# Output layer moved from a stage of its own into the last diffusion step

### Which function is being tuned?

```python
# L0 (GNN layer): h = relu(layernorm(x)); gated messages per edge, summed per node, two-layer update
h = jnp.maximum(_layernorm(x, axis=-1), 0.0)
x = x + gnn(h, edge_index, edge_attr_64, ...)
# L1 (diffusion layer), on the same 3125 nodes and 53125 edges
h = jnp.maximum(_layernorm(x, axis=-1), 0.0)
y = jax.nn.silu(h @ W_in.T + b_in)
out, term = y, y
for i in range(1, 7):
    term = segment_sum(term[src], dst) * inv_deg[:, None] / i
    out = out + term
x = x + (out @ W_out.T + b_out)      # the output layer, 256 to 256
```

### What does the change do?

`diffusion` takes the output layer in. In the last step, after the 25 products of tile n, TensorE transposes tile n-1 of `acc` and multiplies tile n-2, already turned and copied by ScalarE, with the output weights; VectorE adds the product of tile n-2 to `x1` into `result`, which lies in the space of a term that is no longer read. Six parcels of five (at the end four and one) tiles are stored as they become ready. The weights and the bias are loaded when `diffusion` begins, and GpSimd adds the bias, copied to all partitions, to all rows of `x1` in one operation. The bias products are gone. Transposes and products use the two PSUM banks of the counts. `gathered_diffusion` has an output layer of its own inside its condition, by chunks as before, and ends the kernel.

```diff
--- before.py
+++ after.py
@@ -1085,7 +1085,7 @@
             dve.wait_ge(low_ready, NP)
 
 
-def diffusion(nc, t):
+def diffusion(nc, t, Wout, bout, out):
 
 
     with ExitStack() as ctx:
@@ -1105,6 +1105,15 @@
         fullest = sb("fullest", [128, 4], FP32)
         ps = [ctx.enter_context(nc.psum_tensor(f"ps_term{i}", [128, 512], FP32)) for i in range(SL)]
         ps_count = [ctx.enter_context(nc.psum_tensor(f"ps_count{i}", [128, 512], FP32)) for i in range(2)]
+        result = term[0].bitcast(FP32)
+        bo_all = sb("bo_all", [128, D], FP32)
+        dT = hot_part[:, :, :, :].rearrange("p r c j -> p (r c j)")[:, 0:8 * P].bitcast(FP32).rearrange("p (s m c) -> p s m c", s=2, m=2)
+        w_out, x1_ready, turned3, copied3, out_done, result_ready, stored = (
+            sem("r_" + n) for n in ("w_out", "x1_ready", "turned", "copied", "out_done", "result_ready", "stored"))
+        psD = ps_count[0][:, :].rearrange("p (s m c) -> p s m c", s=2, m=2)
+        psO = ps_count[1][:, :].rearrange("p (s d) -> p s d", s=2)
+        LAST = (NSTEPS - 1) * NT
+        PARCELS = ((0, 5), (5, 10), (10, 15), (15, 20), (20, 24), (24, NT))
         names = ["product", "low_ready", "val_ready", "high_ready", "rest_ready", "term_ready", "acc_ready",
                  "made", "hot_ready", "window_done", "taken", "full_set", "full_all", "crowd_set", "chain"]
         (product, low_ready, val_ready, high_ready, rest_ready, term_ready, acc_ready,
@@ -1116,7 +1125,7 @@
 
         def later(eng, do):
 
-            for i in range(1, NSTEPS):
+            for i in range(1, NSTEPS - 1):
                 at = i * NT
                 for n in range(SL):
                     do(i, Turn(0, n, SL), at)
@@ -1132,6 +1141,18 @@
             pool.memset(fullest[:, :], 0.0).then_inc(made, 1)
             pool.wait_ge(full_set, 1)
             pool.partition_all_reduce(fullest[:, 1:2], fullest[:, 0:1], 128, bass.bass_isa.ReduceOp.max).then_inc(full_all, 1)
+            pool.wait_ge(w_out, 32)
+            pool.tensor_tensor(t.x1[:, :, :], t.x1[:, :, :], bo_all[0:P, :].rearrange("p (o d) -> p o d", o=1).to_broadcast([P, NT, D]),
+                               ALU.add).then_inc(x1_ready, 1)
+
+        @block.sync
+        def _(sp):
+            sp.dma_start(t.wo[:, :, :], Wout.rearrange("(m p) n -> p m n", p=128)).then_inc(w_out, 16)
+            sp.dma_start(bo_all[:, :], bout.partition_broadcast(128)).then_inc(w_out, 16)
+            for a, b in PARCELS:
+                sp.wait_ge(result_ready, b)
+                move(sp, out.rearrange("(n p) d -> p n d", p=P)[:, a:b, :], result[:, a:b, :], stored)
+            sp.wait_ge(stored, LAND * len(PARCELS))
 
         @block.tensor
         def _(pe):
@@ -1169,9 +1190,35 @@
                             pe.wait_ge(term_ready, at + (k + 1 - NT))
                         last = spread(odd, n, k)
                     last.then_inc(product, 1)
+                    if at == LAST:
+                        turn_out(n - 1)
+                        multiply_out(n - 2)
+
+            def turn_out(n):
+                if n >= 0:
+                    pe.wait_ge(acc_ready, LAST + n + 1)
+                    if n > 0:
+                        pe.wait_ge(copied3, n)
+                    for m in range(2):
+                        last = nc.tensor.transpose(psD[:, n % 2, m, 0:P], acc[:, n, m * 128:(m + 1) * 128], t.ident[0:P, 0:P])
+                    last.then_inc(turned3, 1)
+
+            def multiply_out(n):
+                if n >= 0:
+                    if n == 0:
+                        pe.wait_ge(w_out, 32)
+                    pe.wait_ge(copied3, n + 1)
+                    if n > 0:
+                        pe.wait_ge(result_ready, n)
+                    for m in range(2):
+                        last = nc.tensor.matmul(psO[0:P, n % 2, :], dT[:, n % 2, m, :], t.wo[:, m, :], start=(m == 0), stop=(m == 1))
+                    last.then_inc(out_done, 1)
 
             for i in range(1, NSTEPS):
                 step(i % 2, i * NT)
+            turn_out(NT - 1)
+            multiply_out(NT - 2)
+            multiply_out(NT - 1)
 
         @block.scalar
         def _(act):
@@ -1212,11 +1259,18 @@
             def do(i, g, at):
                 tile = bass.ds(g.n, 1)
                 lower(i, tile, g.slot, g.n + at)
-                if i < NSTEPS - 1:
-                    upper(i, tile, g.slot, g.n + at)
-                    remainder(i, tile, g.slot, g.n + at)
+                upper(i, tile, g.slot, g.n + at)
+                remainder(i, tile, g.slot, g.n + at)
 
             later(act, do)
+            for n in range(NT + 1):
+                if n < NT:
+                    lower(NSTEPS - 1, slice(n, n + 1), n % SL, LAST + n)
+                if n > 0:
+                    act.wait_ge(turned3, n)
+                    if n > 2:
+                        act.wait_ge(out_done, n - 2)
+                    nc.scalar.activation(dT[:, (n - 1) % 2, :, :], psD[:, (n - 1) % 2, :, 0:P], ACT.Copy, scale=t.scale[:, 1:2]).then_inc(copied3, 1)
 
         @block.vector
         def _(dve):
@@ -1275,10 +1329,19 @@
                 residue(i, tile, g.slot, g.n + at)
 
             later(dve, do)
-            dve.wait_ge(acc_ready, NSTEPS * NT)
-
-
-def gathered_diffusion(nc, t, y_dram, term_dram, ids_dram):
+            for n in range(NT + 2):
+                if n < NT:
+                    value(NSTEPS - 1, slice(n, n + 1), n % SL, LAST + n)
+                    residue(NSTEPS - 1, slice(n, n + 1), n % SL, LAST + n)
+                if n == 2:
+                    dve.wait_ge(x1_ready, 1)
+                    dve.wait_ge(term_ready, LAST)
+                if n > 1:
+                    dve.wait_ge(out_done, n - 1)
+                    v.tensor_tensor(result[:, n - 2, :], t.x1[:, n - 2, :], psO[0:P, (n - 2) % 2, :], ALU.add).then_inc(result_ready, 1)
+
+
+def gathered_diffusion(nc, t, y_dram, term_dram, ids_dram, out):
 
 
     with ExitStack() as ctx:
...
@@ -1364,6 +1439,28 @@
                         last.then_inc(product, 1)
 
                     pipeline(pe, NG, 0, step)
+                pe.wait_ge(chain, NSTEPS)
+                for c in range(NCHUNK + 1):
+                    if c < NCHUNK:
+                        if c > 0:
+                            pe.wait_ge(copied, c)
+                        turn_chunk(nc, psT, acc_c[:, c, :, :], t.ident).then_inc(turned_, 1)
+                    if c > 0:
+                        pe.wait_ge(copied, c)
+                        if c > 1:
+                            pe.wait_ge(res_ready, c - 1)
+                        multiply_chunk(nc, psO, dT[:, (c - 1) % 2, :], t.wo).then_inc(out_done, 1)
...
@@ -1425,14 +1527,13 @@
             (psT[:, full, 0:(2 * CH - 4 * full) * P], out[:, full * 4 * P:2 * CH * P])]
 
 
-def multiply_chunk(nc, psO, xT, w, ones, bias_parts):
+def multiply_chunk(nc, psO, xT, w):
 
     for n in range(CH):
         to = psO[0:P, n // 2, (n % 2) * D:(n % 2 + 1) * D]
         for m in range(2):
             u = 2 * n + m
-            nc.tensor.matmul(to, xT[:, u * P:(u + 1) * P], w[:, m, :], start=(m == 0), stop=False)
-        last = nc.tensor.matmul(to, ones[0:3, 0:P], bias_parts[:, :], start=False, stop=True)
+            last = nc.tensor.matmul(to, xT[:, u * P:(u + 1) * P], w[:, m, :], start=(m == 0), stop=(m == 1))
     return last
 
 
@@ -1441,78 +1542,6 @@
     even = CH // 2
     return [(psO[0:P, 0:even, :].rearrange("p b (h d) -> p (b h) d", h=2), tiles[:, 0:2 * even, :]),
             (psO[0:P, even:even + 1, 0:D], tiles[:, 2 * even:CH, :])]
-
-
-def node_output(nc, t, Wout, bout, out):
-
...
-        @block.tensor
-        def _(pe):
-
-            for c in range(NCHUNK + 1):
-                if c < NCHUNK:
-                    if c > 0:
-                        pe.wait_ge(copied, c)
-                    turn_chunk(nc, psT, acc[:, c, :, :], t.ident).then_inc(turned_, 1)
-                if c > 0:
-                    if c == 1:
-                        pe.wait_ge(w_in, 4 * 16)
-                        pe.wait_ge(b_split, 1)
-                    pe.wait_ge(copied, c)
-                    if c > 1:
-                        pe.wait_ge(res_ready, c - 1)
-                    multiply_chunk(nc, psO, dT[:, (c - 1) % 2, :], wo, t.ones_h, bop).then_inc(out_done, 1)
...
 class Tables:
@@ -1583,12 +1612,12 @@
                 prepare(nc, t, x, src, dst, attr, in_order, h_dram, ids_dram, W1, b1, W2, b2)
             edge_messages(nc, t, h_dram, attr, in_order[2], U1, c1, U2, c2, Win, bin_)
             node_stage(nc, t, y_dram, ids_dram)
+        t.wo = keep(ctx)("wo", [128, 2, D], FP32)
         with ExitStack() as graph:
             t.counts = graph.enter_context(nc.sbuf_tensor("counts", [128, NT, CW], FP8))
             t.term.append(graph.enter_context(nc.sbuf_tensor("term1", [P, NT, 2 * D], FP16)))
-            diffusion(nc, t)
-        gathered_diffusion(nc, t, y_dram, term_dram, ids_dram)
-        node_output(nc, t, Wout, bout, out)
```

(31 more changed lines are left out.)

### Where does the old version spend its time?

The page is one execution under the profiler, slowest core; times in us unless marked ns, Lnnn a source line. Parts: engine busy times, 40 slices in busy tenths (PEclk is TensorE's granted clock), DMA queues, the critical chain, the costliest instruction groups (busy, mean ns, idle before and its releaser), DMA issues. The chain is left out here.

```text
span 1823.6 us, 31157 instructions
## 1 busy us (share of the span) xinstructions
PE 1720.7 (94%) x8958; PEld 1087.0 (60%) x8958; DVE 920.1 (50%) x1847; ACT 900.1 (49%) x1802; POOL 588.2 (32%) x524
## 2 busy tenths in 40 slices
PE   2699999999999998897899999999999999999977
PEld 1477777777777776775566654444444444444444
DVE  6377777777777778555666652222222222221111
ACT  2488888888888885455566652222222222220010
POOL 3577777777777774523000000000000000000000
PEclk8699999999999998999899999999999999999989
DMA  6444444444444442001000000000000000000002
GB/s 156 113 113 112 113 113 112 114 112 113 113 112 114 112 114 63 15 23 45 4 1 1 1 1 0 1 1 1 1 0 1 1 1 1 1 0 1 1 7 70
DMA packets 102207, 90.21 MB, mean 49 GB/s; under 512 B 72757, under 2 KB 87802, under 8 KB 102120
## 3 DMA queue, kind: packets, MB, share of 16 engines
q0 software_dynamic: 22304, 58.80, 11.3%
q1 hardware_dynamic: 78952, 29.46, 6.6%
q10 hardware_dynamic: 874, 0.95, 0.2%
HBM read 79.55 MB, written 10.03 MB: 49 GB/s over the span
## 5 line engine op out<-in xcount | busy, mean ns | idle before, releaser
L1140 PE MATMUL ps_term<-term,counts 125*128 125x512 f16 x3750 | 880.8, 382 | 0.0
L1140 PEld LDWEIGHTS ps_term<-term,counts 125*128 125x128 fp8e4 x3750 | 367.8, 98 | 444.2 <-issue 2.5
L587 POOL DMA_INDIRECT hg<-h_nodes,src_of x440 | 502.3, 1142 | 146.7 <-issue 133.5
L612 PE MATMUL psG<-w,hid 128*128 128x256 f32 x1760 | 428.2, 386 | 0.0
L612 PEld LDWEIGHTS psG<-w,hid 128*128 128x128 f32 x1760 | 317.8, 190 | 72.3 <-ACT psG L657 34.5
L1239 DVE SCALAR_TENSOR_TENSOR val<-ps_term,inv_deg,low_sum 125x256 f32<-125x256 f32 x150 | 72.5, 483 | 501.3 <-ACT low_sum L1192 501.3
L1192 ACT ACTIVATE low_sum<-ps_term,inv_deg 125x256 f32<-125x256 f32 x150 | 71.0, 473 | 392.2 <-PE ps_term L1140 392.2
L706 DVE TENSOR_TENSOR sums<-sums,psA 125x257 f32 x440 | 184.8, 420 | 47.9 <-DVE sums L706 46.5
L733 DVE SCALAR_TENSOR_TENSOR msg<-gate,hg 128x1024 f32<-128x1024 f32 x110 | 134.8, 1225 | 88.7 <-ACT gate L688 88.7
L1150 PE MATMUL ps_count<-hot_key,hot_part 128*128 128x125 f16 x625 | 168.6, 277 | 8.1 <-DVE hot_key L1231 6.9
L688 ACT ACTIVATE gate<-psG 128x512 f32<-128x512 f32 x220 | 131.2, 596 | 48.2 <-PE psG L612 48.2
(11 more groups left out here) (221 smaller groups left out, 1299.7 us busy)
## 6 DMA issues: line engine op xcount, KB each, us to landing
attr_tile<-in_edge_attr SPq DMA_DIRECT2D x440, 32.0 KB
hg<-h_nodes,src_of POOLq DMA_INDIRECT x440, 2.9
x<-in_x SPq DMA_DIRECT2D x5, 560.0 KB
h_nodes<-h SPq DMA_DIRECT2D x5, 560.0 KB
out<-x SPq DMA_DIRECT2D x5, 560.0 KB
y_nodes<-acc SPq DMA_DIRECT2D x12, 224.0 KB
u<-in_L_gnn_U SPq DMA_DIRECT2D x1, 512.0 KB
x<-in_x SPq DMA_DIRECT2D x5, 65.0 KB
```

What stands on the lines that cost most here:

```text
L587: pool.indirect_dma_start(out=hg[:, n % DEEP, j % NW, :], out_offset=None, in_=h_dram[:, :], in_offset=bass.IndirectOffsetOnAxis(ap=t.src_ ...
L612: last = nc.tensor.matmul(psG[:, j, :], hid[:, g.slot, j % 2, m, j // 2 * WIN:(j // 2 + 1) * WIN], w2[:, m, :], start=False, stop=(j % 2 = ...
L1140: return nc.tensor.matmul(ps[b % SL][:, 0:2 * D], pe_at, term[n][:, k, :], start=(k == 0), stop=(k == NT - 1))
```

### How long did it take before?

| what | value |
|---|---|
| time, median of 3 runs | 1826.84 us (1823.01 to 1829.7) |
| the profiled execution's own time | 1825.7 us |
| its span | 1823.6 us |
| TensorE busy over the span | 1720.7 us (94%) |
| VectorE, ScalarE, GpSimd busy | 920.1, 900.1, 588.2 us |
| mean granted TensorE clock | 0.97 |
| granted clock, 1740 to 1755 us | 1.00 |
| granted clock, 1765 to 1775 us | 0.50 |
| granted clock, 1785 to 1805 us | 1.00 |
| granted clock, 1805 to 1815 us | 0.66 |

### What was predicted before the run?

TensorE was taken to bound the last step: 1758.9 + 24 tiles x 1.4 = 1792.5 us, the tail to 1798.2, then store and close 4.3 and handover 5.2 to 1807.7. Forecast 1811.5 us, from 1806 to 1819.

### What happened to the run time?

Faster: a run takes 1.3% less time than it did.

| | before | after |
|---|---|---|
| time, median | 1826.84 us (1823.01 to 1829.7, 5 runs) | 1803.76 us (1791.12 to 1806.61, 5 runs) |
| ratio, 95% interval | | 0.9866 (0.9838 to 0.9894) |
| time of the profiled execution | 1825.7 us | 1791.12 us |
| its span | 1823.6 us | 1789.4 us |
| first count product (TensorE) | 871.8 us | 865.6 us |

The profiled execution of after is not the usual one: it is 12 us faster than the other four, which lie from 1803.07 to 1806.61. So the trace shows the faster form, and what separates the two has to come from other kernels' traces.

A forecast was written before the change was run, and what follows sets the result against it.

The forecast's parts named there:

- TensorE set the pace in the last step: Last diffusion step: TensorE runs without a pause to about 1758.9 us, one tile each 5.4 us.
- the inputs of transposes and products were ready a tile ahead: Output work in the last step: inputs finished a tile earlier, so no wait, only a change of operand types.
- copies and adds of ScalarE and VectorE fitted into their idle time: Last step: ScalarE and VectorE work about one microsecond per tile, so the added copies and adds fit in idle time.
- The rival: Last step: float32 work between float16 products drains TensorE, over 1 us more per tile, about 1837 us; unlikely, slower given 0.03.
- 1.4 us a tile: Last step: output work added to TensorE per tile by transposes, float32 products and type change, over 24 tiles.
- The 0.1: Last step, per tile: estimated 0.1 us for the change of operand types on TensorE.
- The 1.06: Last step, per tile: two float32 output products, 1.06 us net, drawn as 1.13.
- the tail: After the last product: accumulation 1.9 us, transposes, copy, products and adds 3.8, store and close 4.3, handover 5.2.
- the handover that came last: End of kernel: the 5.2 us handover removed before the layer returns, as the untaken gathered stage now comes last.
- GpSimd's add "fits in idle time": Diffusion: GpSimd's add of the bias and the weight loads fit in long before the last step; no cost given.

The follow-up runs named there:

- the kernel with the bias part alone: Kernel before, with GpSimd adding the bias to the carried rows during diffusion, bias products gone, output layer still its own stage: 1815.63 us, ratio 0.9934.

### Why the prediction missed

The forecast was 1811.5 us, from 1806 to 1819; the changed kernel took 1803.76 us, 23.1 less than the kernel before.

**Main cause of the outcome.** The output layer left its own stage, where TensorE waited for copies, adds, a handover and its own clock, and went between the tiles of the last step, where it waits for nothing. The moving by itself, with the bias products kept, took 19.3 us off (1826.22 to 1806.91). In the traces, the stretch from the start of the last diffusion product to the end fell from 65.1 to 13.3 us, and the steps ahead of it grew by 23.8. With the same work put behind the last product in the same block, each tile cost 1.70 us and not 1.08, the span was 14.4 us longer, and nothing was left of the gain over a separate stage without bias products; part of the 1.70 is that each product there waits for the add just before it, and a looser wait was not run. Dropping the bias products was worth 0.34 us a tile between the tiles, 25 x 0.34 = 8.5 us. Two effects of the new GpSimd add lie on top: about 7 us gained at the start of the program, and 13 us lost at a step's end in six executions of nine. 19.3 + 8.5 + 7 - 13 = 22, beside the measured 23.1.

**What held.** TensorE set the pace in the last step; the inputs of transposes and products were ready a tile ahead; copies and adds of ScalarE and VectorE fitted into their idle time. (The forecast gave ScalarE about 1 us of work a tile before the change; it was 0.47.) The trace of the changed kernel has no wait of TensorE in the 126 us from 1640 to 1766, and its granted clock is 1.00 there. The rival, that a change of operand types drains TensorE for over 1 us a tile, fell: the 25 products between the float32 groups take 5.40 us as before.

**Step that was mis-sized: 1.4 us a tile.** It was the sum of 0.26 for transposes, 1.06 for products and 0.1 for the change of types. Measured: 0.21 + 0.87 + 0 = 1.08, over 24 tiles 7.7 us less. The 0.1 stood on no row, and nothing of it was found. Also, only 23 tiles' transposes and 22 tiles' products start ahead of the last diffusion product; those of one more tile run while ScalarE and VectorE finish the last one. That is 24.0 us where 24 x 1.08 = 25.9 would stand, 1.9 less. The 1.06 was read from a chain where a three-row bfloat16 product stood behind each pair. With that product taken out and nothing else done to the stage, the pair fell to 0.91 us. So the four instructions bore part of the cost of their neighbour. The removed bias product was worth 0.40 us a tile in its own stage (1.31 to 0.91), not 0.25; put back between the tiles of the last step it cost 0.34 (6.82 for 6.48).

**Step that was mis-sized: the tail.** Forecast 5.7 us of work and 9.5 us for store, close and handover; measured 5.2 and 7.7, 2.3 us less. From the last add to the end it was 4.7 us before the change, so the handover that came last added 3.0 and not 5.2.

**Step that failed: GpSimd's add "fits in idle time".** GpSimd was idle, but its add of 13.7 us held a VectorE operation for as long: 13.94 us in one trace, 13.71 in another, for 0.43 us of work. What it costs depends on which operation is caught. Behind the change of configuration described below, the add came to start at the close of the first diffusion step, where the term for the next is finished. When the accumulation was caught, TensorE went on. When the subtraction just ahead of it was caught, TensorE waited 10.53 us, the clock granted in the 10 us from 1090 to 1100 was 0.60, and the six steps' products took 892.9 us from the first to the last and not 880.4. In the two traces the order was decided by 0.24 and 0.27 us, and the changed kernel's nine executions split three to six. With the add held back to the middle of the third step all four executions lay from 1788.4 to 1792.6 us, 12.9 us under the changed kernel's median of 1803.76. That the add's place makes the slower group is shown by that run. That the slower six have this very hold is inferred: a trace of one of the six was not taken, only of the kernel with the bias part alone.

The Trainium skill, "SBUF — State Buffer", section "SBUF: two separate sides", says that the port pair shared by VectorE and GpSimd is an exclusive lock for the whole instruction, which a VectorE operation with two SBUF inputs also asks for. The traces agree: subtraction and accumulation, with both inputs in SBUF, were held for 9.5 to 13.9 us, while the scaled sum with one input in PSUM ran in its usual 0.48 us inside GpSimd's add, at 1262.82 us.

**Step that was missing: the start of the program.** Nothing in the diff touches it, and still GpSimd's first operation moved from 10.23 to 1.12 us and the first count product from 871.8 to 865.6. All five kernels with an ordinary GpSimd operation behind the all-reduce (a maximum over the partitions, GpSimd's last operation in the kernel before) start early, both without one start late (10.23 and 10.5 us), and a 0.6 us operation of that kind in the kernel before took 6.9 us off the time. The rows give the mechanism as far as they go: there is a configuration change of GpSimd ahead of the first operation, one ahead of the all-reduce and, if an ordinary operation follows, a third, behind which GpSimd is idle for 7.1 to 7.6 us. The kernel before ends in the all-reduce's configuration, the changed one in the ordinary one. I read it so that the next execution finds what the last one left, and spends some 9 us at its start on a reload if that is the wrong one. That it carries over from execution to execution is argued from this, not shown by a trace of two in a row; a program prepared differently for its extra operation would leave the same traces.

The Trainium skill, "GPSIMD Engine Reference", section "Instruction dispatch", says that the first call of a freshly loaded kernel pays a load of about 6 us that no instruction in the profile shows. The rows agree in kind; here the idle stretch behind the change was 7.1 to 7.6 us in mid-program and 9.3 us at the start (0.9 to 10.2).

**How the sum came out near.** The forecast's parts add up to a span of 1807.7 us; the faster execution's was 1789.4, 18.3 less. Of these, 7.7 are the size of the work per tile, 1.9 the tiles counted too many, 0.2 other differences in the steps, 2.3 the tail and 6.2 the start. The forecast then put 3.8 us between span and time, where the profiled executions before and after show 2.1 and 1.7, so some 2 us more were too high. Against all this stand 13 us of held VectorE in most executions. The median alone, 8 us under the forecast, shows none of these: only the parts taken one by one do. The part with the bias alone even landed on its expected 1815 us (1815.6) by the same cancelling. That the forecast was off by 8 us and not by 20 is luck.

### What carries over to other kernels?

An output stage behind the last step of an engine that sets the pace gains when it goes between that step's tiles, one or two behind: here it then cost 1.08 us a tile, against 1.70 behind the last product tile by tile and 1.26 there in chunks of five, because each hand-over was a tile old. A long GpSimd operation is not free because GpSimd is idle: look at which VectorE operations it can catch, and tie it by a semaphore to a place where buffers cover its whole length. When the executions of a kernel fall into groups, one trace shows one group; find the operation pair whose order is within a few tenths of a microsecond before weighing the medians.

### What did the runs show of the hardware that was not expected?

- A GpSimd add over 6400 float32 elements on 125 partitions took 13.7 to 14.0 us and held one VectorE operation with two SBUF inputs for up to 13.94 us, while one with a PSUM input ran beside it in 0.48 us.
- Two GpSimd configurations take turns in this program. A change to the ordinary one behind the all-reduce left GpSimd idle for 7.1 to 7.6 us; a program that ended with the all-reduce began its first operation at 10.2 to 10.5 us, one that ended with an ordinary operation at 1.1 us.
- A three-row bfloat16 product of 256 columns between float32 and float16 groups cost 0.34 us, and 0.40 us among float32 groups, for 0.25 us in the chain.
- Float16 products that follow float32 ones lost nothing: 25 in 5.40 us.
